# A state-space layer gated by a mixture of experts: the prologue reordered and pipelined over one more turn

### What does this kernel compute?

```python
xn = layernorm(x)                                   # per token
h  = layernorm(xn) * norm_w + norm_b                # attention branch
xs, z = split(h @ Win)                              # 128 -> 256 + 256
xs = silu(causal_conv4(xs) + conv_b)
dt = softplus(xs @ dt_w + dt_b);  B = xs @ Bp;  Ct = xs @ Cp
A  = -exp(A_log)                                    # 256 channels x 64 states
# over time: state = state * exp(dt*A) + (dt*xs)*B ;  y = sum_s state*Ct
s  = xn + ((y + xs * D) * silu(z)) @ Wout
# feed-forward branch: 2 shared experts, and the 2 best of 8 routed ones
scores = sigmoid(xn @ centroids);  gk, i = top_k(scores, 2) / scores.sum
f  = xn + shared(rms(xn)) + sum_k gk[k] * routed[i[k]](rms(xn))
out = x + s * silu(f)
```

### What was edited?

The instructions of the prologue are put in another order, and buffers are doubled. (1) Mean and variance come from `bn_stats`, one instruction a 128-token column, and the second layer normalization's statistics are worked out from the first's on small columns, without the two passes over all tokens and the squares on ACT. (2) Scores, the choice of experts and the slots come before the turns instead of between turn 0 and turn 3; the normalized rows for the experts are made on ACT in a region of their own. (3) In the turns x and z swap two pairs of PSUM banks, the convolution reads PSUM itself, and the copy with padding is gone. (4) The softplus of a batch is finished by DVE one turn later, with two places for its inputs and three for x; the casts of B's parts to bf16 move from DVE to ACT. (5) B's diagonal rows are computed with C and B and then transposed, instead of being projected by matmuls of their own. (6) All gates are transposed at once in two halves. (7) The first group's loads go out before the last turn's end, POOL's wait for the scatters with its drain is gone, and the first expert block comes in later in the first group. The loops over turns are unrolled. The steady groups are otherwise the same code. The diff, cut to its core; lines of the functions that it replaces stand in the kernel above.

```diff
+            for p in range(1, NB + 2):
+                if p < NB:
+                    store_z(p)
...
+                if p == NB - 1:
+                    sp.wait_ge(s["z_projected"], NB)
+                    sp.wait_ge(s["dt_u_stored"], 32)
+                    sp.wait_ge(s["b_stored"], 16 * 3 * NQ)
+                    sp.wait_ge(s["c_stored"], 16)
+                    sp.wait_ge(s["zeros_stored"], 16)
+                    for dst, src in ((dt_in, dt_d), (u_in, u_d)):
+                        sp.dma_start(dst[:, 0, :, :], src[:, :, 0:L].rearrange("h p t -> p h t")
+                                     ).then_inc(s["dt_u_loaded"], 16)
+                if p < NB:
+                    store_x(p)
+                if p == NB - 1:
+                    sp.wait_ge(s["gates_stored"], 32)
+                    sp.wait_ge(s["z_stored"], 16 * NB)
+                    sp.sem_inc(s["product_ready"], 2 * CG)
+                    load_c(0, 0, 0, 0)
+                    load_b_row(0, 0, 0)
+                if 2 <= p:
+                    store_dt(p - 2)
+                if p == NB + 1:
+                    load_c(0, 0, 1, 0)
+                if 2 <= p:
+                    store_b(p - 2)
+                if p <= NB:
+                    store_c(p - 1)
+            sp.wait_ge(s["x_stored"], 16 * NB)
+            sp.wait_ge(s["dt_u_stored"], 32 * NB)
+            sp.wait_ge(s["c_stored"], 16 * NB)
+            sp.wait_ge(s["b_stored"], 16 * 3 * NQ * NB)
+            sp.wait_ge(s["xn_stored"], 16)
             load_open(0)
+            for n in range(IN_FLIGHT):
+                sp.wait_ge(s[f"x_sorted{n}"], 16 * TOPK * NT // IN_FLIGHT)
...
+                act.wait_ge(s["rms_scale_made"], k + 1)
+                act.wait_ge(s["xn_made"], k + 1)
+                for j in range(halves[k].start, halves[k].stop):
+                    ins = nc.scalar.activation(rms_tok[:, j, :], xn_tok[:, j, :], ACT.Copy, scale=stats[:, 7, j:j + 1])
+                ins.then_inc(s["rms_made"], 1)
...
-            for n in range(IN_FLIGHT):
-                pool.wait_ge(s[f"x_sorted{n}"], 16 * TOPK * NT // IN_FLIGHT)
-            pool.wait_ge(s["w1_scaled_stored"], 32)
-            pool.drain().then_inc(s["product_ready"], 2 * CG)
-
...
+            def take_dt(b):
+                nc.scalar.preload_act_table_set("natural_log_exp_and_others")
+                act.wait_ge(s["dt_projected"], b + 1)
+                if b >= 2:
+                    act.wait_ge(s["dt_u_made"], b - 1)
+                for h in range(NH):
+                    nc.scalar.activation(dt_raw[b % 2][:, h, :], ps[4 + h][:], ACT.Relu, bias=dt_b_cols[h])
+                for h in range(NH):
+                    ins = nc.scalar.activation(exp_abs[b % 2][:, h, :], ps[4 + h][:], ACT.Abs, bias=dt_b_cols[h])
+                ins.then_inc(s["dt_taken"], 1)
+            def take_b_c(b):
+                act.wait_ge(s["c_b_projected"], b + 1)
+                if b >= 2:
+                    act.wait_ge(s["b_stored"], (b - 1) * 16 * 3 * NQ)
+                nc.scalar.copy(b_new[b % 2][:, 0, :], ps[6][B_ROW:P, :]).then_inc(s["b_first_made"], 1)
+                if b:
+                    act.wait_ge(s["c_stored"], b * 16)
+                    act.wait_ge(s["bt_turned"], b)
+                nc.scalar.copy(c_new, ps[6][0:B_ROW, :]).then_inc(s["c_copied"], 1)
+            def third_part(b):
+                act.wait_ge(s["b_rest_made"], b * 2 + 2)
+                nc.scalar.copy(b_new[b % 2][:, 2, :], b_rest).then_inc(s["b_split"], 1)
+            def exp_and_log(b):
+                act.wait_ge(s["dt_taken"], b + 1)
+                nc.scalar.activation(exp_abs[b % 2], exp_abs[b % 2], ACT.Exp, scale=-1.0).then_inc(s["exp_made"], 1)
+                act.wait_ge(s["exp_made"], b + 1)
+                nc.scalar.activation(log_w[b % 2], exp_abs[b % 2], ACT.Ln, bias=1.0).then_inc(s["log_made"], 1)
+            def second_part(b):
+                act.wait_ge(s["b_rest_made"], b * 2 + 1)
+                nc.scalar.copy(b_new[b % 2][:, 1, :], b_rest).then_inc(s["b_second_made"], 1)
...
+            for p in range(NB + 2):
+                if 0 < p < NB:
+                    silu_z(p)
+                if p < NB:
+                    silu_x(p)
+                if p == NB - 1:
+                    for part in range(2):
+                        act.wait_ge(s["u_turned"], part + 1)
+                        nc.scalar.copy(utflat[:, part * L:(part + 1) * L], ps[part][:]).then_inc(s["ut_copied"], 1)
+                if 1 <= p <= NB:
+                    take_dt(p - 1)
+                    take_b_c(p - 1)
+                if p >= 2:
+                    third_part(p - 2)
+                if 1 <= p <= NB:
+                    exp_and_log(p - 1)
+                if p == 1:
+                    nc.scalar.activation(neg_a[:], neg_a[:], ACT.Exp).then_inc(s["neg_a_made"], 1)
+                    act.wait_ge(s["neg_a_made"], 1)
+                    nc.scalar.activation(neg_a[:], neg_a[:], ACT.Copy, scale=-1.0).then_inc(s["neg_a_made"], 1)
+                if 1 <= p <= NB:
+                    second_part(p - 1)
+                    copy_bt(p - 1)
+            act.wait_ge(s["neg_a_made"], 2)
             act.wait_ge(s["xn_stored"], 16)
             dflat = dt_in.rearrange("p n h t -> p (n h t)")
...
                         evict_ffn(last)
                     if i == 4 and block_before:
                         evict_block(u - 1)
-                    if i == 6 and block:
+                    if i == 6 and block_before and block:
...
+                if block and not block_before:
+                    copy_x_block(u)
                 hidden_tiles(u, g, block)
...
+                for one in range(j.start, j.stop):
+                    ins = vector.bn_stats(parts_of_x[:, one, :], x_tok[:, one, :])
+                link(ins)
...
+            def convolve(b):
                 for h in range(NH):
-                    dve.wait_ge(s["silu_x_made"], b * NH + (h + 1))
-                    ins = vector.tensor_scalar(conv_out[:, h, :], conv_in[:, h, 0:L], convw_sb[:, h, 0:1], None, ALU.mult)
+                    x_ps = ps[2 * (b % 2) + h]
+                    dve.wait_ge(s["x_projected"], b * NH + (h + 1))
+                    if b:
+                        dve.wait_ge(s["silu_x_made"], (b - 1) * NH + (h + 1))
+                    ins = vector.tensor_scalar(conv_out[:, h, :], x_ps[:], convw_sb[:, h, K - 1:K], None, ALU.mult)
                     for j in range(1, K):
...
+                        link(ins)
+                        ins = vector.scalar_tensor_tensor(conv_out[:, h, j:L], x_ps[:, 0:L - j],
+                                                          convw_sb[:, h, K - 1 - j:K - j], conv_out[:, h, j:L],
+                                                          ALU.mult, ALU.add)
                     ins.then_inc(s["conv_made"], 1)
...
+            def first_rest(b):
+                dve.wait_ge(s["b_first_made"], b + 1)
+                if b:
+                    dve.wait_ge(s["b_split"], b)
+                vector.tensor_tensor(b_rest, ps[6][B_ROW:P, :], b_new[b % 2][:, 0, :], ALU.subtract
                                     ).then_inc(s["b_rest_made"], 1)
...
+            def dt_and_u(b):
                 dve.wait_ge(s["exp_made"], b + 1)
...
+                if b == 0:
+                    dve.wait_ge(s["xn_stored"], 16)
+                link(vector.tensor_scalar(soft_sum, exp_abs[b % 2], 1.0, -1.0, ALU.add, ALU.add))
+                link(vector.tensor_tensor(soft_sum, exp_abs[b % 2], soft_sum, ALU.subtract))
+                dve.wait_ge(s["log_made"], b + 1)
+                link(vector.tensor_tensor(soft_sum, soft_sum, log_w[b % 2], ALU.add))
+                dve.wait_ge(s["b_second_made"], b + 1)
+                vector.tensor_tensor(b_rest, b_rest, b_new[b % 2][:, 1, :], ALU.subtract).then_inc(s["b_rest_made"], 1)
+                if b:
+                    dve.wait_ge(s["dt_u_stored"], 32 * b)
+                link(vector.tensor_tensor(dt_new, soft_sum, dt_raw[b % 2], ALU.add))
+                vector.tensor_tensor(u_new, dt_new, silu_x_new[b % 3], ALU.mult).then_inc(s["dt_u_made"], 1)
             steps = [0]
                 vector.tensor_copy(slots[:], slot_f).then_inc(s["slots_made"], 1)
             choose_experts()
...
+            place_tokens()
+            for p in range(NB + 2):
+                if p < NB:
+                    convolve(p)
+                if p == 2:
+                    first_rest(0)
+                if p >= 2:
+                    dt_and_u(p - 2)
+                if 2 <= p <= NB:
+                    first_rest(p - 1)
             dve.sem_inc(s["scanned"], SCANS)
             uflat = u_in.rearrange("p n h t -> p (n h t)")
...
+            def project_x(b):
+                if b:
+                    pe.wait_ge(s["silu_z_made"], b)
                 else:
...
+            def project_z(b):
+                if b:
+                    pe.wait_ge(s["conv_made"], b * NH)
+                else:
```

(114 more changed lines are left out.)

475 lines of the change are left out of this document (153 added, 322 removed).

### What does the profiler show before the change?

The page is one execution under the profiler, slowest core; times in us unless marked ns, Lnnn a source line. Parts: engine busy times, 40 slices in busy tenths (PEclk is TensorE's granted clock), DMA queues, the critical chain, the costliest instruction groups (busy, mean ns, idle before and its releaser), DMA issues. The chain is left out here.

```text
span 1833.4 us, 43669 instructions
## 1 busy us (share of the span) xinstructions
PE 1576.0 (86%) x13460; PEld 821.8 (45%) x13460; DVE 1651.5 (90%) x1785; ACT 1396.1 (76%) x2600; POOL 1439.9 (79%) x718
## 2 busy tenths in 40 slices
PE   1777648999999999999999999988989889898888
PEld 1543324444544444444444444444444444444444
DVE  6799549999999999999999999999999898999987
ACT  3477748888788878887888888888879687797872
POOL 1026547888888988888888888888898798988876
PEclk9698769999999999999999999999999999999999
DMA  8435565656766766567656766665565554655533
GB/s 238 146 126 189 169 169 118 143 134 163 168 139 138 167 170 138 137 152 177 142 137 138 186 153 138 141 150 130 106 132 143 133 127 98 144 121 122 136 78 77
DMA packets 208967, 261.82 MB, mean 143 GB/s; under 512 B 26802, under 2 KB 104892, under 8 KB 208700
## 3 DMA queue, kind: packets, MB, share of 16 engines
q1 hardware_dynamic: 204772, 252.04, 57.6%
q0 software_dynamic: 4096, 8.40, 1.5%
HBM read 216.32 MB, written 43.79 MB: 142 GB/s over the span
## 5 line engine op out<-in xcount | busy, mean ns | idle before, releaser
L704 POOL TENSOR_TENSOR arena<-arena 128x1024 f32<-128x1024 f32 x512 | 1201.3, 2361 | 217.2 <-DVE arena L1222 175.2
L1222 DVE TENSOR_TENSOR_SCAN arena<-arena,ps 128x512 f32<-128x512 f32 x944 | 1084.6, 1202 | 68.0 <-POOL arena L704 30.5
L944 ACT ACTIVATE arena<-arena,neg_A 128x512 f32<-128x512 f32 (+1 forms) x944 | 628.3, 713 | 65.7 <-DVE arena L1222 64.3
L1400 PE MATMUL ps<-arena 128*64 128x128 f32 x6912 | 470.9, 281 | 132.9 <-DVE arena L1222 105.8
L1414 PE MATMUL ps<-arena,ident 64*64 64x512 f32 x4096 | 559.2, 618 | 1.7 <-POOL arena L704 1.6
L1400 PEld LDWEIGHTS ps<-arena 128*64 128x64 f32 x6912 | 375.7, 138 | 357.9 <-DVE arena L1222 184.0
L1204 DVE TENSOR_TENSOR ps<-arena,ps 128x512 f32<-128x512 f32 x512 | 325.4, 681 | 35.6 <-PE ps L1386 31.7
L950 ACT ACTIVATE arena<-ident,b_turned 128x128 f32<-128x128 f32 x864 | 273.1, 388 | 0.0
L1414 PEld LDWEIGHTS ps<-arena,ident 64*64 64x64 f32 x4096 | 107.9, 132 | 164.0 <-issue 157.1
L671 POOL DMA_INDIRECT x_rms_by_expert<-arena,slots x64 | 70.0, 1093 | 132.9 <-DVE slots L1157 92.1
L887 ACT ACTIVATE arena<-ps,arena 128x256 f32<-128x256 f32 x160 | 67.0, 470 | 115.3 <-PE ps L1481 115.3
(11 more groups left out here) (173 smaller groups left out, 1091.7 us busy)
## 6 DMA issues: line engine op xcount, KB each, us to landing
arena<-c_scratch SPq DMA_DIRECT2D x128, 1024.0 KB, 8.6
arena<-w_routed_scaled SPq DMA_DIRECT2D x40, 256.0 KB
arena<-in_L_ffn_W_r_dram SPq DMA_DIRECT2D x40, 256.0 KB
arena<-c_scratch SPq DMA_DIRECT2D x40, 256.0 KB, 3.5
arena<-w_shared_tiles SPq DMA_DIRECT2D x128, 64.0 KB
x_rms_by_expert<-arena SPq DMA_DIRECT2D x1, 5120.0 KB, 27.6
arena<-x_rms_by_expert SPq DMA_DIRECT2D x40, 128.0 KB, 2.6
routed_by_expert<-arena SPq DMA_DIRECT2D x40, 128.0 KB, 8.5
```

The costliest lines, as they stand in the source:

```text
L704: nc.gpsimd.tensor_tensor(products[:, i % RING, :, :], states[:, i % 2, :, :], c_rows[:, i // CG, i % CG, :].unsqueeze(1).broadcast_to((P, ...
L944: nc.scalar.activation(decay[:, 2 * i + h, :], dflat[:, ds(slot + h * L, L)], ACT.Exp, scale=aflat[:, ds(col, 1)]).then_inc(s["decay_ready ...
L1222: vector.tensor_tensor_scan(states[:, i % 2, h, :], decay[:, m, :], ps[bank][:], 0.0, ALU.mult, ALU.add).then_inc(s["scanned"], 1)
L1400: ins = mm(bank[HP * r:HP * r + HP, c * P:(c + 1) * P], u_turned[:, odd, c, h * P + HP * r:h * P + HP * r + HP], diag[:, c, :], start=True ...
```

### What were the times without the change?

| what | value |
| --- | --- |
| time, median of 3 runs | 1833.13 us (1832.91 to 1833.4) |
| the profiled execution: its time, its span | 1835.35 us, 1833.4 us |
| PE / DVE / ACT / POOL busy over the span | 86% / 90% / 76% / 79% |
| stretch 0 to 75 us (statistics, turning): DVE busy | 52.02 us of 75 |
| stretch 75 to 200 us (scores and turns): DVE, ACT, PE busy | 112.27, 88.84, 98.24 us of 125 |
| stretch 200 to 285 us (last turn, start of the groups): DVE, ACT, POOL busy | 38.54, 49.42, 38.85 us of 85 |
| stretch 320 to 1800 us (the groups): DVE, POOL busy | 1393.93, 1291.66 us of 1480 |

### What happened to the run time?

Faster: a run takes 3.1% less time than it did.

The changed kernel takes 1775.3 us (median of 4 runs, 1774.95 to 1776.55) against 1833.02 us (1832.82 to 1833.4): a ratio of 0.9685, with a 95% interval of 0.967 to 0.97. That is 57.7 us less. The profiled execution took 1776.55 us, with a span of 1774.7 us.

What follows compares the result with a forecast made beforehand. Before the second group, the turns (55 + 12 + 79 + 15 = 161 us) and POOL's 64 scatters (55 + 110 = 165) bind; that group starts at 205 instead of 281.6, gaining about 77: 1,756 us, range 1,740 to 1,777.

Steps and rivals of the forecast that it cites:

- statistics, scores and slots: Ahead of the turns: all three done at about 55 us instead of 116.5.
- A turn on DVE: Six later turns: two convolutions of about 2.8 us, five softplus passes of about 1.2, two subtractions of 0.7; some 13.2 us.
- The two opening turns: First two turns after the slots: about 12 us together.
- the time gains what the second group's start gains: Whole kernel: later groups are the same code, so an earlier second group, 281.6 to 205, gains about 77 us.
- The way to a slower kernel: PE, ACT and DVE hand-overs in series, 26 us a turn: first scan at 278, 1,876 us; slower by over 0.2%: 0.03.
- the end of the turns: Last dt and u ready near 161 us: 55 + 12 + 79 + 15.
- the drain: Work after the eight turns, up to the last dt and u: some 15 us.
- 17.1 us for a turn of the kernel before: Kernel before: a turn's length on DVE, from one end of the softplus to the next.
- scatters and turns meet: Before the first scan: scatters end near 165 us, dt and u near 161, so both chains meet at about 165.
- 110 us for the scatters: POOL's 64 scatters at the pace of before, 1.72 us each, from slots at 55 to near 165 us.
- The expert rows: First group: rows reach PE near 174 us instead of 253.9.
- the 28 carried over from before: First group: 28 us from expert rows on PE to the second group's first scan, which comes near 202 to 206.

### Why the prediction had the direction right and the size too large

**The main cause of the gain.** By its timelines before and after, DVE has less to do ahead of the turns, and so both chains that the first group needs end earlier: POOL's scatters, which wait for the slots, and the turns, which make dt and u. Before, DVE was done with the normalization at 63.7 us, began the first convolution at 72.1, and broke the turns off for 19.1 us to choose experts and make the slots; after, it is done with the normalization at 31.4 and has the slots made as well at 54.2. The slots were ready at 54.2 instead of 116.5 us, so POOL's scatters were out by 183.2 instead of 227.8; and dt and u of the last batch were ready at 181.1 instead of 219.0. Of these 37.9 us, 17.8 are the earlier first convolution and 19.1 the work for the experts that no longer stands between the turns. The turns themselves became hardly shorter, 126.8 us instead of 127.9: one in the middle takes 13.3 to 13.7 us instead of 14.6, and the waits at their beginning and end used up nearly all of that. The second group's first scan moved from 281.6 to 226.1, which is 55.5 of the 57.7 us gained, and a steady group kept its 23.8 us.

Both chains are needed. With the scatters alone held back until the sixth turn, the kernel took 1818.6 us: 43 of the 57.7 us were lost. With the softplus alone put back in its own turn, and the orders of ACT, PE and SP that go with it, it took 1807.0 us: 31.7 us were lost. That the two losses add up to 75 us, more than the gain, fits two chains in parallel: the later one sets the start, whichever of them is held back.

Neither of these two runs is the kernel before, so neither loss is the share of one part of the change. The scatters held back were out at 238.1, 10.3 us later than before, and still the second group came 9.3 us earlier than before: from the last scatter to it 34.3 us passed instead of 53.8, for the first scan did not wait for POOL's drain (11.98 us before) and PE not for the expert rows (14.11 us before). That was not tried by itself. With the softplus put back in the new order, turns took 15 to 17 us, longer than the 14.6 of before, and two waits for ACT of 13.5 and 15.4 us stood at their end. So 31.7 us is what this order costs beside the rest of the change, and not what the later softplus gained over the kernel before.

**What was right.** It was forecast that statistics, scores and slots end at about 55 us; the slots were written at 54.2. A turn on DVE was put at 13.2 us; it took 13.3 to 13.7 from 89 to 143 us, where DVE was busy 51.3 of 54 us. There is some luck in it: the two convolutions, put at 2.8 us each, took 3.0, and one of the five softplus passes, put at 1.2 us, took 0.7, so that the two misses nearly cancel. The two opening turns were put at 12 us; DVE's first four convolutions took 12.1. It was said that the groups keep their code and their pace, and that the time gains what the second group's start gains; so it was, within about 3 us between the two profiled executions. The way to a slower kernel, hand-overs in series at 26 us a turn, did not come: long waits for hand-overs stood only at the turns' beginning and end. The forecast was a gain of 77 us and 57.7 were measured; 1775.3 us lies just inside the upper end of the range of 1,740 to 1,777.

**What failed: the end of the turns.** The prediction's sum had 55 us up to the slots, 12 for the two opening turns, 79 for six more and 15 for the drain, which is the work behind the last convolution's turn: dt and u at 161 us. It was 181.1. The prediction took the middle of the turns for all of them. It left out what DVE waits for where the pipeline of PE, ACT and DVE fills (5.07 us for PE's projection, 3.89 us for ACT's cast), and it put the drain, in which two batches' softplus is left, at 15 us without a row for it, where 25.3 were measured (from 155.8, when DVE had finished the sixth batch's dt and u, to 181.1). Together that is 19.3 of the 20.1 us. It also took 17.1 us for a turn of the kernel before; that was the seventh batch's, and the turns in the middle took 14.6, so the new order saves about 1 us a turn and not 4. In the drain there is no convolution left to fill DVE's time while it waits. One piece of it stands in ACT's and PE's timelines of the changed kernel, in order of cause:

```profile
155.31 1.97 PE L1360 MATMUL ps<-ident,arena 128*128 128x128 f32 x8 [8.58 <-DMA arena<-u_scratch]
...
161.78 5.53 PE L1299 MATMUL ps<-arena,dtw_sb 128*128 128x512 f32 x8 [4.50 <-ACT arena L794]
```

```profile
156.46 0.58 ACT L847 COPY arena<-ps 128x512 f32<-128x512 f32 x1 [6.27 <-PE ps L1360]
...
162.86 0.61 ACT L810 CAST arena<-arena 32x512 bf16<-32x512 f32 x1
```

The transposes of the first group's u stand in PE's order ahead of the last batch's projections. PE waits 8.58 us for their load, ACT waits 6.27 us for them, ACT's cast of a third B part, which DVE's next subtraction needs, comes at 162.9, and DVE, done at 155.8, goes on at 163.6. Yet this wait is not worth its length: with these transposes moved behind the last batch's work, dt and u and the second group came only 4.3 us earlier, and the kernel took 1772.96 us (1770.61 to 1776.38), which does not part it from the 1775.3 us of the change. Another wait took its place: DVE stood 6.34 us for the store of the previous batch's u. By these traces the drain's length lies in several waits that cover each other; what it would be without all of them was not tried.

**What failed: that scatters and turns meet.** The prediction had the first scan at about 165 us, when the last scatter and the last dt would come together. The first scan came at 182.3, and the turns alone set it. At first sight the two still met, as the last scatter went out at 182.3 too, slowed from 1.7 to 2.0 us each. But POOL's first product behind them waited 1.52 us for DVE. With only 16 of the 64 scatters POOL waited 102 us, the way from the first convolution to the second group took 172.1 us against 171.8, and the kernel took 1777.3 us. There was no gain in it. So the sum's 110 us for the scatters, which were 128.6 (54.7 to 183.2), was too small without harm, as the turns ended too late for it to matter. Whether the scatters would have set the start if the turns had ended at 161, no run shows.

**What failed a little: the first group.** It was sized at about 40 us from first scan to the second group's (165 to 205), and took 43.8. The expert rows were expected on PE at 174 and came at 203.4, 21 us behind the first scan and not 9; the 9 us had no row behind them, before it was 19.4 (253.9 against 234.5). From there to the second group 22.7 us passed instead of the 28 carried over from before, which gave part of it back. So the miss of 21 us in the second group's start (226.1 against 205) is 17.3 from the later first scan and 3.8 from the first group.

**What stays open.** The 43.8 us of the first group, 20 more than a steady one, were not split in full: a run with the expert rows loaded earlier and their block put two states sooner brought the last wait ahead of the second group from 12.98 to 6.86 us and the stretch from the turns' end to that group from 45.0 to 39.9, but its time of 1773.43 us (1768.8 to 1777.67) doesn't part it from the change. Nor were the other parts of the change tried alone (statistics in one instruction a column, swapped banks, B's diagonal rows, gates in two halves); the statistics and the order of the scores are both in the 62.3 us by which the slots came earlier. How much of the gain each makes is read from where DVE's time went, not from a run.

### What carries over to other kernels?

When two chains must both end before a stage can start, a change of either is worth only what the other leaves: look for what the released engine waits for right after its last piece (here POOL, 1.52 us for DVE), and not for which chain ended at nearly the same time. Size a software pipeline by three terms, fill, steady turns and drain, and take the drain from the waits that the steady turns cover: here a steady turn became 1 us shorter and the eight turns together only 1.1 us. A long wait in an engine's own order gives back only what the next wait behind it does not take, so look for that one (a store that frees a place, here) before counting on the first.

### What did the runs show of the hardware that was not expected?

In some executions the same work of TensorE ahead of the turns ran slower, and the record of the clock does not say why. The timeline of PE shows the expert scores of the first tokens, first in the changed kernel, then in the kernel with the expert rows loaded earlier, which does the same there:

```profile
24.80 4.01 PE L1262 MATMUL ps<-cent_sb,arena 128*128 128x8 f32 x32
```

```profile
24.78 6.83 PE L1265 MATMUL ps<-cent_sb,arena 128*128 128x8 f32 x32
```

The 32 matmuls took 6.83 instead of 4.01 us. The same two kernels by stretch, in the same order:

```profile
30.00:40.00 10.00, 10.00 (x66) 9.80 (x65) 2.16 (x4) 9.97 (x28) 0.00 (x0) 0.71 1.13 355
```

```profile
30.00:40.00 10.00, 10.00 (x49) 10.00 (x49) 1.81 (x3) 7.92 (x24) 0.00 (x0) 1.00 1.13 357
```

In ten microseconds the quicker execution did 66 matmuls at a recorded clock of 0.71, a mean of the two levels, and the slower one 49 at a recorded 1.00 (2.4 GHz); PE was busy without a gap in both. The slower record can't be the whole truth. The executions profiled of the kernels with 16 scatters and with the scatters held back show the same 6.83 us. In all three the first convolution began at 58.9 to 59.5 us and not at 54.3, so about 5 us of the spread among runs of one kernel may come from there; that was not shown, since only one run of each left a trace. The mean recorded clock of all runs hints at it: with the expert rows loaded earlier, the runs with 0.975 took 1768.8 and 1769.88 us and those with 0.976 and 0.977 took 1777.67 and 1776.97; with the late transposes of u, alone and with 16 scatters, the two higher clocks go with the two longer times too, but with 16 scatters alone they do not. All four runs of the changed kernel have 0.973 to 0.975. If that is the cause, the expert rows loaded earlier gain about 6 us on its 1775.3 and the late transposes about 4, near what their traces show; it was not tried. The Trainium skill, page "TensorE: Matmul & The Clock Gate", Part 1 (Seeing it yourself), says that on trn2 the clock gate's events in a trace have been seen to be unreliable; these two rows agree with that. What set the slower pace stays open.

The scatters' pace was not a constant either. By the first and last of the 64, a step took 2.03 us in the changed kernel (127.6 us for 63 steps), 1.74 us with the softplus back in its own turn (109.9 us) and 1.78 us with the scatters held back (112.3 us). Over these stretches the DMA engines moved 215, 199 and 156 GB/s, so the slowest ran beside the most traffic, but the other two are in no order with it, and the cause was not tried.
